# Moving the turned context tiles 128 bytes (modulo 256) within SBUF

### Which function is being tuned?

```python
q = (text_hidden @ Wq).reshape(B, T_text, N_HEADS, HEAD_DIM).transpose(0, 2, 1, 3)
k = (vision_tokens @ Wk).reshape(B, T_vis, N_KV_HEADS, HEAD_DIM).transpose(0, 2, 1, 3)
...
scores = jnp.einsum('bhtd,bhsd->bhts', q, k) / scale
mask = vision_mask[:, None, None, :]
scores = jnp.where(mask, scores, -jnp.inf)
attn = jax.nn.softmax(scores, axis=-1)
...
return out @ Wo
```

### What was edited?

The two tiles are allocated ahead of four small statistics tiles and no longer behind them. The four small tiles together take 128 bytes of a partition, so the context tiles' place behind a multiple of 256 bytes goes from 64 to 192; the four small tiles move up by 2,048 bytes, the size of the two context tiles. The tiles ahead of and behind this group stay where they were. No instruction is added, taken away or reordered.

```diff
         xt_hi = sb("xt_hi", [P, ND, T], F32R)
         xt_lo = sb("xt_lo", [P, ND, T], F32R)
+        cxT_hi = sb("cxT_hi", [P, T], F32R)
+        cxT_lo = sb("cxT_lo", [P, T], F32R)
         lnq_rstd = sb("lnq_rstd", [P, NB, NT])
         ln_mv = sb("ln_mv", [P, NT, 2])
         ln_ve = sb("ln_ve", [P, NT])
         ln_rstd = sb("ln_rstd", [P, NT])
-        cxT_hi = sb("cxT_hi", [P, T], F32R)
-        cxT_lo = sb("cxT_lo", [P, T], F32R)
         ident = sb("ident", [P, P])
```

### What did one profiled run look like?

How to read it: one execution, slowest core, us unless ns; L and a number is a source line. 1 busy time by engine, 2 the same in 40 slices (tenths; PEclk the granted TensorE clock), 3 DMA queues, 4 the chain that set the end, 5 groups by cost and what they waited for, 6 DMA issues and landing times.

```text
span 384.9 us, 8390 instructions
## 1 busy us (share of the span) xinstructions
PE 374.2 (97%) x2966; PEld 353.0 (92%) x2966; DVE 299.0 (78%) x982; ACT 233.3 (61%) x616; POOL 162.1 (42%) x260
## 2 busy tenths in 40 slices
PE   7899999999999999999999999999999999999996
PEld 6788799999799999999999999999999899999896
DVE  4798889889967889787867999787768876665644
ACT  1798787867544466766554466766554676664332
POOL 2113876874633344344453345246343333332232
PEclk9999999999999999999999999999999999999999
DMA  7999200000000200000000200000000000000000
GB/s 238 341 360 400 87 32 2 2 2 0 3 2 0 84 3 3 2 1 3 0 29 2 60 1 2 0 3 3 1 29 2 0 3 0 3 2 0 23 9 27
DMA packets 15193, 16.93 MB, mean 44 GB/s; under 512 B 1584, under 2 KB 14128, under 8 KB 15152
## 3 DMA queue, kind: packets, MB, share of 16 engines
q1 hardware_dynamic: 15152, 16.40, 12.6%
HBM read 15.34 MB, written 1.05 MB: 43 GB/s over the span
## 4 chain that ended last, share of the span: by engine, by line
PE 80%; DVE 10%; ACT 4%; POOL 2%; issue 2%; DMA 1%; DVEq 0%; POOLq 0%
PE bank_qa L405 12%; PE bank_u L640 7%; PE bank_o L659 7%; PE bank_pt L624 7%; PE bank_s L604 7%; PE bank_s L405 5%; PE bank_o L663 4%; PE bank_u L644 3%; PE bank_s L612 3%; PE bank_s L522 3%; PE bank_pt L405 3%; PE bank_u L744 2%; PE bank_x L414 2%; PE bank_pt L522 1%; PE bank_pt L552 1%
## 5 line engine op out<-in xcount | busy, mean ns | idle before, releaser
L1314 POOL TENSOR_SCALAR prob<-prob,row_inv,valid_b 128x256 f32<-128x256 f32 x128 | 70.2, 558 | 84.4 <-DVE row_inv L1684 84.4
L1010 ACT ACTIVATE prob<-prob,row_min 128x256 f32<-128x256 f32 x128 | 64.2, 503 | 40.4 <-DVE row_min L1676 40.3
L1689 DVE TENSOR_TENSOR pt_lo<-bank_pt,pt_hi 128x512 fp32r<-128x512 f32 x64 | 43.9, 685 | 14.7 <-ACT pt_hi L963 14.7
L1676 DVE CUSTOM_DVE_ANT_0 prob<-bank_s,masked 128x256 f32<-128x256 f32 x128 | 48.5, 417 | 0.9 <-ACT masked L992 0.6
L1325 POOL TENSOR_TENSOR act_lo<-act_raw,act_hi 128x256 fp32r<-128x256 f32 x32 | 24.1, 754 | 44.0 <-ACT act_hi L1077 43.9
L963 ACT ACTIVATE pt_hi<-bank_pt 128x512 fp32r<-128x512 f32 x64 | 37.6, 587 | 4.0 <-PE bank_pt L624 3.7
L624 PE MATMUL bank_pt<-ident,prob 128*128 128x128 f32 x256 | 39.3, 275 | 0.4 <-POOL prob L1314 0.3
L604 PE MATMUL bank_s<-cxT_hi,qa_hi 128*128 128x256 f32 x128 | 37.7, 316 | 0.0
L405 PE MATMUL bank_qa<-xt_lo,a_hi 128*128 128x256 f32 x126 | 35.3, 280 | 0.0
L405 PE MATMUL bank_qa<-xt_hi,a_lo 128*128 128x256 f32 x126 | 35.2, 280 | 0.0
L405 PE MATMUL bank_qa<-xt_hi,a_hi 128*128 128x256 f32 x126 | 35.2, 279 | 0.0
(11 more groups left out here) (325 smaller groups left out, 1190.0 us busy)
## 6 DMA issues: line engine op xcount, KB each, us to landing
wq_raw<-in_wqT SPq DMA_DIRECT2D x4, 512.0 KB, 7.1
wo_raw<-in_wo SPq DMA_DIRECT2D x4, 512.0 KB, 7.9
w_raw<-in_w12T SPq DMA_DIRECT2D x2, 704.0 KB, 7.6
gate_raw<-in_gateT SPq DMA_DIRECT2D x2, 576.0 KB, 7.2
up_raw<-in_upT SPq DMA_DIRECT2D x2, 576.0 KB, 8.9
down_raw<-in_downT SPq DMA_DIRECT2D x2, 576.0 KB, 10.8
x<-in_x SPq DMA_DIRECT2D x4, 256.0 KB, 5.7
guT<-in_guT SPq DMA_DIRECT2D x4, 256.0 KB, 3.3
```

What stands on the lines that cost most here:

```text
L1010: act.activation(row, row, ACT.Exp, scale=-1.0, bias=row_min[:, h % 2, t:t + 1], accum_out=row_sum[:, h % 2, t:t + 1]).then_inc(S["s_exp"], 1)
L1314: pool.tensor_scalar(row, row, row_inv[:, h % 2, t:t + 1], valid_b[:, 0:1], ALU.mult, ALU.mult).then_inc(S["s_norm"], 1)
L1676: dve.tensor_tensor_reduce(out=prob[:, h % 2, t, :], in0=src[:, t * T:(t + 1) * T], in1=masked[:, :], scale=1.0, scalar=3.0e38, op0=ALU.ad ...
L1689: dve.tensor_tensor(pt_lo[:, :, cols], bank["pt"][:, :].rearrange("p (s t) -> p s t", s=2), f32(pt_hi[:, :, cols]), ALU.subtract).then_inc ...
```

### What were the times without the change?

| what | value |
|---|---|
| time, median of 3 runs | 386.93 us (386.61 to 387.21) |
| time of the profiled execution | 386.64 us |
| its span | 384.9 us |
| TensorE matmuls busy | 374.2 us, 97% of the span |
| VectorE busy | 299.0 us, 78% |
| ScalarE busy | 233.3 us, 61% |
| GpSimd busy | 162.1 us, 42% |
| granted TensorE clock, mean | 0.999 of full |

### What was expected?

The prediction took TensorE, busy 97% of the span, to set the time; 384 score matmuls gaining 0 to 1.5 ns take 0 to 0.6 us, likeliest 0.3, off 386.93, giving 386.6 us, range 385.5 to 387.6.

### Did it help?

Change in run time: -0.14%.

The changed kernel takes 386.44 us in the median of 22 runs (386.09 to 387.14), the kernel before 386.96 us (386.61 to 387.72) beside it. The ratio is 0.9986, 95% interval 0.998 to 0.9992: 0.5 us faster, a small gain but clear of the noise.

What follows compares the result with a forecast made beforehand.

Steps and rivals of the forecast that it cites:

- TensorE sets the time: Whole kernel: TensorE matmuls busy 374.2 us, 97% of the span, so a score matmul's gain or loss counts nearly in full.
- No part for the small statistics tiles that also move: Small statistics tiles shifted by 2,048 bytes: touched only by short instructions of engines with time to spare, so they cannot count.
- The gain sits in the 384 score matmuls that stream the moved tile: Score matmuls streaming the context: 384 x 0 to 1.5 ns, 0 to 0.6 us taken off 386.93.
- The expected 0.3 us: Likeliest gain within the score matmuls' 0 to 0.6 us, under 0.1% of the time.
- Scores from byte 64 and queries from byte 192 step alike, 118 ns: Trace from 318.69 to 319.87 us: five score steps and five query steps take 0.59 us each, 118 ns a step.
- The head that was read: Stretch from 318.69 to 319.87 us, score steps then query steps, used to compare the two places of the streamed tile.
- The surplus of one to two nanoseconds: Score steps at byte 64: with starts rounded, at most one to two nanoseconds longer than query steps.
- the three score steps: First three score steps of the stretch read: 0.36 us, 120 ns each.
- The way to a slower kernel: New place meets the queries worse by 4 ns: 384 x 4 ns, 1.5 us, 388.4 us; slower by over 0.2% given 0.12.

### Why was the prediction right in its time and wrong in its reason?

The forecast was 386.6 us, most likely within 0.2% and if anything faster; the kernel took 386.44 us against 386.96, ratio 0.9986 (0.998 to 0.9992). The time was met, by a wrong path. (A "step" is the distance from one matmul's start to the next one's; "byte 64" and "byte 192" are a tile's place behind a multiple of 256 bytes; "short" steps are those of 113 to 115 ns.)

- **TensorE sets the time, so a change of pace counts nearly in full.** Its matmuls are busy for 97% of the span before and after, but only about half arrives: the queries and the projection got 1.06 us shorter, the medians 0.5 us.
- **No part for the small statistics tiles that also move.** Held: with these tiles moved (to another place) and the context left where it was, the kernel took 387.4 us against 387.13, ratio 1.0004, and the query steps summed to the same 44.82 us.
- **The gain sits in the 384 score matmuls that stream the moved tile, 0 to 1.5 ns each.** This step failed. The score steps sum to 49.96 us before and 49.96 us after. The gain is in matmuls whose operands didn't move: 378 query steps 44.82 to 44.25 us, 384 projection steps 46.80 to 46.31 us. The expected 0.3 us and the measured 0.5 us are near each other by coincidence.
- **Scores from byte 64 and queries from byte 192 step alike, 118 ns, so the place costs nothing to speak of.** This is the reading that misled. The head that was read, and those around it, ran at the long pace; elsewhere in the same trace the queries ran at 113 ns in some heads. The queries follow directly on the scores, so they were no independent comparison: whether they run at the short pace depends on how the scores ended and on whether both streamed tiles lie alike. A better comparison is a stretch that streams only one tile, the ternary feed-forward. With the four small tiles ahead of xt, so that xt too lay at byte 64 (387.56 us against 387.13), its short steps went from 154 of 176 to 1, and its sum from 20.64 to 21.37 us. The surplus of one to two nanoseconds that was read from rounded starts isn't there either: the three score steps are 118, 117 and 118 ns.
- **The way to a slower kernel: the pace depends on how the streamed tile lies to the weights, and the new place is the worse one.** Of all that was named this is nearest to what the runs show, with the sign turned round. It had been given a chance of 0.12, and its price, the 4 ns between 114 and 118, is the difference of the two paces.

The main cause, then: TensorE's runs of 128x256 matmuls go at one of two paces, about 113.5 or about 117.5 ns a step, and the place of the streamed tile relative to other tiles decides two things, how often the short pace is reached and whether it is kept. At the old distance the scores ended at the short pace in 7 of the 48 heads whose queries follow directly, and all 7 lost it at the passage to the queries, whose tile lay at the other distance. At the new distance they end at it in 34, and all 34 keep it. So 206 query and projection steps were short before and 481 after. Two experiments settle that it is a distance. With every streamed tile 128 bytes elsewhere and the weights left, the kernel took 388.4 us against 387.3 (ratio 1.0029, 1.0018 to 1.004), with 19 short query and projection steps and 119 short steps in the whole kernel, against 1181 after the change. With every tile of the kernel but the router's shifted by the same 128 bytes, so that the streamed ones are again at byte 64 but the distances are those of the changed kernel, it took 386.65 us against 387.3 (ratio 0.9984, 0.9975 to 0.9993), with 455 short query and projection steps.

That the partner is the weight tile loaded beside the stream is argued, not shown: the shift kept the distances to all other tiles too. The weights alone weren't moved. Nor is it shown that 256 bytes is the period: counted modulo 512 bytes from the weight tiles, the good distance was 192 in every kernel, and the bad one was 320 or 64, so a period of 256 fits, but the fourth distance, 448, was never tried. The page "TensorE: Matmul & The Clock Gate" of the Trainium skill, section "Step-by-step: what each phase is for", says that "Loading the next tile's weights doesn't steal SBUF read bandwidth from the running matmul". No run here sets the weight load apart, so none shows that sentence right or wrong; read as saying that places in SBUF can't matter, it doesn't hold here: the same instructions at the same clock step at 113 or at 118 ns by their tiles' places, and the measurement decides. The same page of the Trainium skill, section "Back-to-back issue gap", gives 262 cycles for an isolated matmul of 256 columns, from which 109 ns at 2.4 GHz is an estimate; the traces here, at a granted clock of 0.998 to 1.0 and thus at the 2.4 GHz level, show 113 ns as the shortest common step with a weight load for each matmul.

Moving one half of the context only gives no gain in the time: with the high half alone 386.83 us against 387.13 (ratio 0.9999, 0.999 to 1.0008), with the low half alone 387.28 (1.0005, 0.9996 to 1.0014). The query steps go halfway in the first (44.46 us) and not at all in the second (44.95 us). The likely reason, that the last two score matmuls ahead of the queries stream the high half, fits but wasn't tested apart.

### What carries over to other kernels?

Where TensorE is busy for nearly the whole span with short matmuls, compare the steps between their starts, not the durations, and look for two values a few per cent apart; allocation order alone can move steps from one to the other. In this kernel it paid to keep all streamed tiles of 256 columns at one place behind a multiple of 256 bytes and all weight tiles at another, and to move a small tile to get there; only two distances were tried, so elsewhere the good one has to be found by trial. Judge a moved operand by a stretch that streams nothing else, since the matmuls behind it may inherit its pace, and the gain or the loss may stand on lines that the change doesn't touch.

### What was unexpected of the hardware?

- The pace is a property of a stretch, not of an instruction: in the changed kernel the same query matmuls run at 113 ns in one head and at 118 ns in the next, at a granted clock of 1.00 from 309 to 345 us, and in all 48 heads whose queries follow directly it is the pace at which the scores ahead ended.
- A passage between streamed tiles at two distances breaks the short pace: 7 of 7 heads lost it from the scores to the queries in the kernel before, and 6 of 6 from the queries to the projection with the context and xt at byte 64; between tiles that lie alike it was kept in 34 of 34 and in 6 of 6.
- A step of 128x256 has two values, not a spread: in the changed kernel's query steps 243 of 378 lie at 113 to 115 ns and 130 at 116 to 120.
- Getting into the short pace has a price of its own in some heads: 203, 127, 126 and 117 ns for the first four score steps of the changed kernel, where the long pace reads 202, 117, 118 and 118 in heads of the kernel before.
- Shifting every tile by 128 bytes reproduced the changed kernel's query sum to 0.01 us (44.26 against 44.25).
